# Packed keys and groups of 256 tokens in a gated cross-attention block on one Trainium2 core

### What is the reference?

```python
xn = layernorm(x)                       # no gain, no bias
Q, K, V = ((xn @ Wq.T + bq), (ctx @ Wk.T + bk), (ctx @ Wv.T + bv))   # each (1024, 16 heads, 16)
score  = einsum('thd,tgd->thg', Q, K)   # 16 x 16 per token
attn   = einsum('thg,tgd->thd', softmax(score), V)
x      = x + tanh(g_xattn) * (attn @ Wo.T + bo)
n      = layernorm(x)
h      = relu(quant8(n) @ ternary(w1).T)        # 256 -> 1024, per-token scale max|.|/127
x      = x + tanh(g_ffn) * (quant8(h) @ ternary(w2).T)   # 1024 -> 256
```

### Which lines change?

- Work goes in 4 groups of 256 tokens (two halves `s` of 128), one program without a loop, most tiles in rings of two. The hidden layer of group i-1 is interleaved with the attention of group i.
- The host lays x out three ways (by token for the statistics, by feature for the projection, by token for the residual) and the context two ways. The loads grow from 2 x 1 MB for x and 1 MB for the context to 3 x 1 MB and 2 x 1 MB.
- x goes into the projection unnormalised: Wq minus its column means (made once on the chip) takes the mean away, and ScalarE multiplies by 1/std when it reads q from PSUM. Biases are added by GpSimd.
- The keys of two tokens, one of each half, are packed into the 32 rows of one block without padding (`k_sb`), and the queries of the two tokens are block-diagonal (`q_pad`, zeros elsewhere). The scores are then 32 x 16 a pair, with no mask and no masked columns. v is treated the same way and needs no TensorE transpose.
- VectorE's 32 x 32 transposes write contiguously; TensorE reads the operands with a stride of 32 elements.
- The second normalisation is done by ScalarE (`centred`, `scaled`), the hidden layer is rounded by its store as bf16, and hmax, hb and hqT work on 1024 columns at a time.
- `keep_warm` stays only at the start (12 products).

The core of the diff:

```diff
-NQ = 4
-NC = 4
-NB = NQ * NC
-BW = 32
+NS = 4
+ST = 256
+STEP = 2 * H * 2 * HD // 2 + HD
...
-q_pad = sb("q_pad", [P, H, BW])
-k_pad = sb("k_pad", [P, H, BW])
-v_pad = sb("v_pad", [P, H, BW])
-q_t = sb("q_t", [P, BW, H])
-k_t = sb("k_t", [P, BW, H])
-v_t = sb("v_t", [P, BW, H])
-v_bd = sb("v_bd", [P, NB, 4 * HD])
+q_raw = ring("q_raw", [P, 2, D], 2)
+k_raw = ring("k_raw", [P, 2, D], 2)
+v_raw = ring("v_raw", [P, 2, D], 2)
+q_pad = ring("q_pad", [P, 2 * STEP], 2)
+v_pad = ring("v_pad", [P, 2 * STEP], 2)
+k_sb = ring("k_sb", [P, H, 2, HD], 2)
+q_t = ring("q_t", [P, 32, 32], 2)
+k_t = ring("k_t", [P, 16, 32], 2)
+v_t = ring("v_t", [P, 32, 32], 2)
+mx = ring("mx", [P, 32], 2)
...
-scores = ps_s[:, :, 0:NC * BW].rearrange("p q (c w) -> p q c w", c=NC)
+scores = ps_a[:, :, 0:128].rearrange("p q (u g) -> p q u g", g=H)
+pv_heads = ps_a[:, :, 128:256].rearrange("p j (r h) -> p h j r", h=H)
...
+def spread(tile):
+    halves = tile[:].rearrange("p (s n) -> p s n", s=2)[:, :, 0:512]
+    return halves.rearrange("p s (a e) -> p s a e", e=32)[:, :, :, 0:HD]
+def blocks(tile):
+    return tile[:, 0:1024].rearrange("p (a e) -> p a e", e=32)
...
-def block_of(tile, n, j):
-    return tile[:].rearrange("p (c j t) h -> p c j (t h)", c=NC, j=4)[:, n, j]
-def v_diag(j):
-    return v_bd[32 * j:32 * j + 32, :, :].rearrange("p (q c) (jj e) -> p c q jj e", q=NQ, jj=4)[:, :, :, j, :]
...
+    def query_bias(i):
+        if i == 0:
+            pool.wait_ge(ld_bq, 16)
+        if i <= 1:
+            pool.wait_ge(pads_ok, 4)
+        if i >= 2:
+            pool.wait_ge(q_t_ok, i - 1)
+        pool.wait_ge(q_raw_ok, 2 * (i + 1))
+        nc.gpsimd.tensor_tensor(
+            spread(q_pad[i % 2]),
+            q_raw[i % 2][:].rearrange("p s (h d) -> p s h d", h=H),
+            bq_sb[:].rearrange("p (h d) -> p h d", h=H).unsqueeze(1).to_broadcast([P, 2, H, HD]),
+            ALU.add).then_inc(q_pad_ok, 1)
...
+    def normalised(i):
+        pool.wait_ge(ex_ok, i + 1)
+        pool.wait_ge(rden_ok, i + 1)
+        nc.gpsimd.tensor_tensor(pn[i % 2][:], ex[i % 2][:], rden[i % 2][:].unsqueeze(2).to_broadcast([P, 32, H]),
+                                ALU.mult).then_inc(pn_ok, 1)
...
-            for j in range(4):
-                last = nc.scalar.activation(v_diag(j), v_blocks(j), ACT.Copy)
-            last.then_inc(v_bd_ok, 1)
-            nc.scalar.activation(ex[:], sc[:], ACT.Exp).then_inc(ex_ok, 1)
...
+    def queries(i):
+        act.wait_ge(q_mm, i + 1)
+        act.wait_ge(rstd1_ok, i + 1)
+        if i >= 2:
+            act.wait_ge(q_pad_ok, i - 1)
+        for s in range(2):
+            nc.scalar.activation(q_raw[i % 2][:, s, :], ps_q[:, s, :], ACT.Copy, scale=rstd1[i][:, s:s + 1]).then_inc(q_raw_ok, 1)
...
+    def centred(i):
+        act.wait_ge(mv2_ok, 2 * (i + 1))
+        act.wait_ge(x2_ok, i + 1)
+        for s in range(2):
+            nc.scalar.activation(u2[i % 2][:, s, :], x2[i % 2][:, s, :], ACT.Identity, bias=mv2[i % 2][:, s, 0:1], scale=-1.0).then_inc(u2_ok, 1)
+    def scaled(i):
+        act.wait_ge(cs2_ok, i + 1)
+        act.wait_ge(u2_ok, 2 * (i + 1))
+        if i >= 2:
+            act.wait_ge(xq_ok, i - 1)
+        for s in range(2):
+            nc.scalar.activation(y2[i % 2][:, s, :], u2[i % 2][:, s, :], ACT.Identity, bias=round_c[:], scale=cs2[i % 2][:, s:s + 1]).then_inc(y2_ok, 1)
...
+    def hidden(m, half):
+        act.wait_ge(hf_ok[half], m + 1)
+        if m >= 2:
+            act.wait_ge(hqT_mm[half], m - 1)
+        nc.scalar.activation(hb[m % 2][:, half, :].rearrange("p (b n) -> p b n", b=2), ps_h[half], ACT.Identity,
+                             bias=c128[:], scale=hf[m % 2][:, half:half + 1]).then_inc(hb_ok[half], 1)
+    def hidden_T(m, half):
+        act.wait_ge(hqT_mm[half], m + 1)
+        if m >= 2:
+            act.wait_ge(y_mm[half], m - 1)
+        nc.scalar.activation(hqT[m % 2][:, half], ps_hqT[half].rearrange("p (k t) -> p k t", k=FC), ACT.Relu,
+                             bias=m128[:]).then_inc(hqT_ok[half], 1)
...
-    def project(i, ps, lhs, w, part, done_sem):
-        for k in range(KC):
-            nc.tensor.matmul(ps, lhs[:, k, :], w[:, k, :], start=(k == 0), stop=False)
-        if isinstance(i, int) and i == 0:
-            pe.wait_ge(ld_b, 16)
-            nc.tensor.matmul(ps, ones[0:1, :], b_sb[0:1, part, :], start=False, stop=True).then_inc(done_sem, 1)
-        else:
-            if isinstance(i, int):
-                pe.wait_ge(b_rows_ok, 2)
-                pe.wait_ge(b_low_ok, 1)
-            nc.tensor.matmul(ps, ones_bf[:], bias_parts[:, part, :], start=False, stop=True).then_inc(done_sem, 1)
-    def weights_times_v(first, end):
-        for n in range(first, end):
-            last = nc.tensor.matmul(ps_pv[:, n * BW:(n + 1) * BW], v_bd[:, n, :], p_t[:, n, :], start=True, stop=True)
-        return last
-    def scores_of(first, end):
-        for n in range(first, end):
-            for j in range(4):
-                for q in range(NQ):
-                    r = slice(32 * q, 32 * q + 32)
-                    last = nc.tensor.matmul(ps_s[32 * j:32 * j + 32, q, n * BW:(n + 1) * BW],
-                                            block_of(q_t, n, j)[r], block_of(k_t, n, j)[r], start=True, stop=True)
-        return last
+    def project(ps, tokens, w, done):
+        for s in range(2):
+            for k in range(KC):
+                last = nc.tensor.matmul(ps[:, s, :], tokens[:, k, s, :], w[:, k, :], start=(k == 0), stop=(k == KC - 1))
+        last.then_inc(done, 1)
+    def column_means():
+        pe.wait_ge(consts_ok, 10)
+        pe.wait_ge(ld_wq, 16)
+        for k in range(KC):
+            last = nc.tensor.matmul(ps_mean, mean_of[:], wq_sb[:, k, :], start=(k == 0), stop=(k == KC - 1))
+        last.then_inc(mean_mm, 1)
...
+    def score(i):
+        pe.wait_ge(q_t_ok, i + 1)
+        pe.wait_ge(k_t_ok, i + 1)
+        if i >= 1:
+            pe.wait_ge(o_tm_ok, i)
+        for u in range(8):
+            for j in range(4):
+                for q in range(4):
+                    rows = slice(32 * q, 32 * q + 32)
+                    last = nc.tensor.matmul(ps_a[32 * j:32 * j + 32, q, 16 * u:16 * u + 16],
+                                            q_t[i % 2][rows, :, 4 * u + j], k_t[i % 2][rows, :, 4 * u + j],
+                                            start=True, stop=True)
+        last.then_inc(s_mm, 1)
+    def weights_times_v(i):
+        pe.wait_ge(p_t_ok, i + 1)
+        pe.wait_ge(v_t_ok, i + 1)
+        for q in range(4):
+            for s in range(2):
+                for u in range(4):
+                    for j in range(4):
+                        rows = slice(32 * j, 32 * j + 32)
+                        col = 128 + 16 * (2 * q + s)
+                        last = nc.tensor.matmul(ps_a[32 * u:32 * u + 32, j, col:col + 16],
+                                                v_t[i % 2][rows, :, 8 * q + 2 * u + s],
+                                                p_t[i % 2][rows, 4 * q + u, 16 * s:16 * s + 16],
+                                                start=True, stop=True)
+        last.then_inc(pv_mm, 1)
...
+    keep_warm(ps_a[:, 0, :], 12)
+    keys(0)
+    column_means()
+    queries(0)
+    values(0)
+    for i in range(NS):
+        score(i)
+        if i + 1 < NS:
+            keys(i + 1)
+        if i > 0:
+            tokens_T(i - 1)
+        if i + 1 < NS:
+            values(i + 1)
+        if i > 0:
+            hidden(i - 1, 0)
+            hidden(i - 1, 1)
+        weights_times_v(i)
+        if i > 0:
+            hidden_T(i - 1, 0)
+        if i + 1 < NS:
+            queries(i + 1)
+        attention_T(i)
+        if i > 0:
+            hidden_T(i - 1, 1)
+            feed(i - 1, 0)
+        outputs(i)
+        if i == 0:
+            weight_total()
+        if i > 0:
+            feed(i - 1, 1)
+    m = NS - 1
+    tokens_T(m)
+    hidden(m, 0)
+    hidden(m, 1)
+    hidden_T(m, 0)
+    feed(m, 0)
+    hidden_T(m, 1)
+    feed(m, 1)
...
+    def centre_weights():
+        dve.wait_ge(mean_mm, 1)
+        nc.vector.tensor_tensor(wq_c[:], wq_sb[:], ps_mean.unsqueeze(1).to_broadcast([P, KC, D]), ALU.subtract).then_inc(wq_ok, 1)
...
-            nc.vector.transpose(q_t[:].rearrange("p t h -> p h t"), q_pad[:]).then_inc(q_t_ok, 1)
+    def query_T(i):
+        dve.wait_ge(q_pad_ok, i + 1)
+        if i >= 2:
+            dve.wait_ge(s_mm, i - 1)
+        nc.vector.transpose(q_t[i % 2][:], blocks(q_pad[i % 2])).then_inc(q_t_ok, 1)
+    def key_T(i):
+        dve.wait_ge(k_sb_ok, i + 1)
+        if i >= 2:
+            dve.wait_ge(s_mm, i - 1)
+        nc.vector.transpose(k_t[i % 2][:], k_sb[i % 2][:].rearrange("p g s d -> p g (s d)")).then_inc(k_t_ok, 1)
...
-            nc.vector.tensor_reduce(mx[:], scores, AX.X, ALU.max).then_inc(mx_ok, 1)
+    def centred_scores(i):
+        dve.wait_ge(s_mm, i + 1)
+        nc.vector.tensor_reduce(mx[i % 2][:], scores, AX.X, ALU.max).then_inc(mx_ok, 1)
+        dve.wait_ge(mx_ok, i + 1)
```

(147 more changed lines are left out.)

1007 lines of the change are left out of this document (383 added, 624 removed).

### Where does the old version spend its time?

The page is one execution under the profiler, slowest core; times in us unless marked ns, Lnnn a source line. Parts: engine busy times, 40 slices in busy tenths (PEclk is TensorE's granted clock), DMA queues, the critical chain, the costliest instruction groups (busy, mean ns, idle before and its releaser), DMA issues. The chain is left out here.

```text
span 137.4 us, 4631 instructions
## 1 busy us (share of the span) xinstructions
PE 117.8 (86%) x1748; PEld 81.4 (59%) x1761; DVE 109.4 (80%) x252; ACT 78.2 (57%) x156; POOL 29.5 (21%) x61
## 2 busy tenths in 40 slices
PE   4979399999689999988898879987898897998972
PEld 1345376776547787666667656766576654754330
DVE  3674648779977879999999999999999998585611
ACT  0444449589456862695269427932893288257290
POOL 5200212155021230422043104410442007002000
PEclk9999959999955599999999999999999999999998
DMA  4977811011102001021102110211100200100101
GB/s 110 300 296 256 265 39 38 5 39 42 41 5 69 15 11 65 5 76 38 38 0 76 38 38 4 73 38 38 38 1 5 76 5 5 38 0 5 38 0 38
DMA packets 7547, 7.92 MB, mean 58 GB/s; under 512 B 813, under 2 KB 7213, under 8 KB 7534
## 3 DMA queue, kind: packets, MB, share of 16 engines
q1 hardware_dynamic: 7312, 7.47, 17.0%
q10 hardware_dynamic: 222, 0.27, 0.8%
HBM read 6.69 MB, written 1.05 MB: 56 GB/s over the span
## 5 line engine op out<-in xcount | busy, mean ns | idle before, releaser
L554 PE MATMUL bank<-p_t,v_bd 128*64 128x32 f32 x256 | 18.1, 226 | 4.0 <-DVE p_t L921 4.0
L554 PEld LDWEIGHTS bank<-p_t,v_bd 128*64 128x64 f32 x256 | 16.4, 140 | 7.4 <-DVE p_t L921 6.0
L525 PE MATMUL ps_s<-ones_bf 128*128 128x512 bf16 x43 | 13.0, 446 | 1.8 <-POOL round_c L325 1.8
L435 ACT ACTIVATE v_bd<-bank 32x256 f32<-32x256 f32 x32 | 12.0, 375 | 3.7 <-PE bank L652 3.4
L562 PEld LDWEIGHTS ps_s<-k_t,q_t 32*32 32x32 f32 x1024 | 10.3, 106 | 5.4 <-issue 5.2
L357 POOL TENSOR_TENSOR ve<-mv,eps_c 128x1 f32<-128x1 f32 x8 | 2.4, 303 | 50.3 <-DVE mv L833 45.0
L427 ACT ACTIVATE aT<-bank 128x256 f32<-128x256 f32 x8 | 3.1, 382 | 17.8 <-PE bank L644 17.8
L562 PE MATMUL ps_s<-k_t,q_t 32*32 32x32 f32 x1024 | 12.3, 206 | 0.0
L540 PE MATMUL bank<-wk_sb,ctx_sb 128*128 128x256 f32 x32 | 10.4, 455 | 2.1 <-ACT h_r L441 2.1
L669 PE MATMUL bank<-wo_sb,aT 128*128 128x256 f32 x32 | 9.9, 436 | 0.0
L540 PE MATMUL bank<-wq_sb,xnT 128*128 128x256 f32 x32 | 9.1, 408 | 0.7 <-ACT xnT L451 0.7
(11 more groups left out here) (105 smaller groups left out, 265.3 us busy)
## 6 DMA issues: line engine op xcount, KB each, us to landing
x_ln<-x_dram SPq DMA_DIRECT2D x8, 128.0 KB, 2.2
ctx_sb<-ctxT_dram SPq DMA_DIRECT2D x8, 128.0 KB, 2.1
w_f<-w1T_dram SPq DMA_DIRECT2D x1, 1024.0 KB, 7.5
x_r<-x_dram SPq DMA_DIRECT2D x8, 128.0 KB, 2.2
w_f<-w2T_dram SPq DMA_DIRECT2D x2, 512.0 KB, 6.3
out_dram<-o_sb SPq DMA_DIRECT2D x8, 128.0 KB, 1.7
wv_sb<-wvT_dram SPq DMA_DIRECT2D x1, 256.0 KB, 4.5
wk_sb<-wkT_dram SPq DMA_DIRECT2D x1, 256.0 KB, 4.7
```

The source lines that it names most:

```text
L435: last = nc.scalar.activation(v_diag(j), v_blocks(j), ACT.Copy)
L525: nc.tensor.matmul(ps_bank, ones_bf[:], ones_bf[:].unsqueeze(1).to_broadcast([P, 4, P]), start=True, stop=True)
L554: last = nc.tensor.matmul(ps_pv[:, n * BW:(n + 1) * BW], v_bd[:, n, :], p_t[:, n, :], start=True, stop=True)
```

### How long did it take before?

| | before |
|---|---|
| device time, median of 3 | 138.75 us |
| span of the profiled execution | 137.4 us |
| PE (TensorE products) busy | 117.8 us (86%), 1748 instructions |
| DVE (VectorE) busy | 109.4 us (80%), 252 |
| ACT (ScalarE) busy | 78.2 us (57%), 156 |
| POOL (GpSimd) busy | 29.5 us (21%), 61 |
| mean granted TensorE clock | 0.947 of full speed |
| HBM traffic | 6.69 MB read, 1.05 MB written |

### Faster or slower?

Change in run time: +2.8%.

The changed kernel takes 143.57 us (median of 4 runs, 141.62 to 145.95), the kernel before 138.78 us on the same chip: 1.0275 times the time, 95% interval 1.0165 to 1.0385. The interval lies above 1, so it is slower; whether by more than 2% is not settled. The predicted range of 114 to 139 us does not hold the measured time.

A forecast was written before the change was run, and what follows sets the result against it. VectorE, the bound at about 27 us per 256 tokens, would yield to TensorE at 24. Start 17 us, groups of 18, 28, 24 and 19 and a tail of 19 gave 125 us, 8 times in 10 between 114 and 139.

The forecast's parts named there:

- each burst of small products: TensorE's scores and weights times v: 256 records each a group, about 12 ns a record; weights times v 3.1 us for 4.5.
- VectorE would stop being the bound: VectorE's work per 256 tokens falls from about 27 to about 18 us, so it no longer sets the pace.
- The contiguous transposes: VectorE's transposes, mostly written contiguously: about 1.4 us per 1024 elements, 5.2 instead of 8.9 us a group.
- TensorE would be the bound at 24 us a group: TensorE, with scores, weights times v and projections, needs 24 us per 256 tokens and sets the pace.
- The four projections: TensorE's four projections keep about 9.5 us a group.
- The sum of the stages: Whole kernel: scores begin at about 17 us, groups of 18, 28, 24 and 19, a tail of 19: 125 us.
- The other side: Strided fp32 operands double the small records' price, 6 us more a group, and TensorE's clock halves in the tail: 150 us; slower 0.15.
- its slower case: The 150 us outcome, in which gaps let TensorE's clock halve in the tail and strided operands cost double; slower 0.15.

### Why was the prediction wrong?

**The main cause, and the step that failed.** The forecast gave each burst of small products 3.1 us of TensorE's time and put at nothing the time in which the engine would stop inside it. The changed kernel gives TensorE 1024 small products of 32 rows and 32 columns of the array (2048 records of product, as many of weight load), in eight bursts of 512 instructions. They take 24.5 us, as forecast, and inside them the engine stops for 20.0 us more. Its instructions come in blocks of 256; a burst uses a block up in 1.5 us, while in the stop looked at closely the next was there only about 3.3 us after the last block was begun, and all nine stops end 2.3 to 2.7 us after a 16 KB transfer on the instruction queue began. Together that is 44.5 of the 140.5 us of span. With each two of the small products made into one of 32 columns, with the columns, the number of results written and the order kept (half of the tokens then get values of other tokens, so it is a test and no cure), the stops fell to 1.3 us and the kernel took 122.75 us instead of 143.57, against 138.78 before. So the bursts are what made the kernel slower than the one before. How much of the 19.6 us that this gave back (142.2 to 122.6 by the means) is supply, how much the products' own 11.6 us, and how much the clock, these runs do not separate.

**The stops alone were not the whole loss.** With the bursts cut in two and larger products between the halves, the stops fell from 20.0 to about 4 us, and only 2.5 us came off the time (median 140.34 us; 142.2 to 139.7 by the means): the wait of TensorE for VectorE's rounded tokens rose from 7.3 to 13.1 us, since the projection that had covered it now stood between the halves, and projections went on at half clock. The stops are therefore not 20 us of loss by themselves; part of them covers waits that the chain of work from engine to engine has anyway.

**VectorE would stop being the bound: right.** Its work was forecast to fall from about 27 to 18 us per 256 tokens; in the third of the four groups it is 14.7, and over the run 69.1 instead of 109.4 us. The contiguous transposes are part of it: 1.25 us for 1024 elements, and 1.95 with the strided writes put back.

**TensorE would be the bound at 24 us a group: the wrong makeup.** The third group takes 26.3 us, 22.4 of them busy. The key and query projections in it run at half clock, 3.63 and 3.73 us where the value projection beside them takes 1.95, and the transposes of the attention rows take 0.99 for 0.60; that is 3.9 us of its busy time, so at full clock it has about 18.5 us of work, not 24. The four projections alone are 7.8 us at full clock where the forecast had 9.5. The forecast had over-counted the work by 5.5 us, and had nothing for the 3.9 us of half clock and the 3.9 us of stops in the bursts. In this group the errors leave 2.3 us, so that its 24 us came near by luck.

**The sum of the stages.** The forecast had 17 us to the first scores, groups of 18, 28, 24 and 19, and a tail of 19. The trace has 15.2, then 24.2, 28.1, 26.3 and 23.6, and 23.1, counted to the end of the span. The first and the last group and the tail make 14.9 us of the excess. The first group has 6.5 us of stops in its bursts for an excess of 6.2, and the last 4.0 for 4.6, but that the numbers match does not show the cause: with the bursts cut in two the first group lost all but 1.3 us of its stops and still took 25.0 us, and with half as many small products it took 18.9. In the tail, which has no bursts, it is the chain of one group handed from engine to engine, with TensorE at clock 0.64; with warming products there the tail took about 20 us instead of 23.1, so some 3 of its 4.1 us of excess are half clock. The start and the two groups in the middle add 0.6 us, and the remaining 3.1 lie between the span and the measured median, which the forecast did not have apart.

**The other side was named with the wrong mechanism.** The forecast saw slower as possible if strided fp32 reads doubled the price of the small products, at 150 us. They do not: the products took 12 ns a record, as forecast. With contiguous reads put back alone they took 20.9 us instead of 24.5, the stops grew from 20.0 to 23.1, and the kernel took 144.79 us. What stopped the engine was the number and density of instructions. In the kernel before it hardly showed, for two reasons that can be read from its code and trace: its scores came in two halves of 64 product records with larger products between them and its weights times v took 71 ns a record (18.1 us for 256), and TensorE ran four of its eight tiles in a loop, during which its trace has no transfer on the instruction queue from 56.6 to 105.9 us. The change wrote the loop out, which the forecast did not price; no run has the new layout in a loop.

**Clock and warming products.** The forecast let TensorE's clock fall only in its slower case; the mean granted clock fell from 0.947 to 0.771, after most warming products had gone with the change. Putting them back in the tail alone gave 141.9 us, in the tail and some waits 142.82 us, both within 0.3 us of the change by the means, with the stops still there. So the loss of the warming products is not the main cause.

### What carries over to other kernels?

Count TensorE's instructions, not only its columns: a packed layout that saves VectorE work but asks for many 32 x 32 products can be bound by their number. Where a burst must be dense, make the products wider and fewer, and compare an engine's idle time put down to "issue" with the count of its instructions and with the transfers on its instruction queue: gaps on an even grid, each ending about as long after such a transfer began, are its supply. Cutting a burst removes the gaps, but look first at what the work put between its parts was covering: here it had covered a wait, and little time came back.

### What did the runs show of the hardware?

- TensorE's instructions arrive in blocks of 256 (16 KB each on queue q8). At 6 ns an instruction the next block came too late by 0.9 to 2.5 us, and by 4.9 us once, while the loads ran at 356 to 385 GB/s. In all nine cases the engine went on 2.3 to 2.7 us after a transfer began. The gaps stood at the same counts of product records whatever the operands' stride was.
- A loop over four tiles of the kernel before ran with no transfer on q8 for 49 us (56.6 to 105.9 us).
- 144 added products in the bursts raised TensorE's busy time by 16.4 us and the kernel's by 3.5: work put into a supply gap costs a fraction of its own time.
- In one trace the granted clock fell to half after 8.30 us in which TensorE had been busy for 7.71, two bursts of small products among them, while in the kernel before it stayed at 1.00 with 13.4 of 16 us busy. Whether it was the 32 x 32 products or the 0.6 us of gap, no run separates.
- TensorE read fp32 operands of 32 and 16 elements with a stride of 128 bytes: 181 product records and their loads took 2.09 us, and 1.69 us with contiguous operands, both at clock 1.00. VectorE's transpose of 1024 elements took 1.25 us with contiguous and 1.95 us with strided writes. With both put back the kernel took 2.2 us more, and the intervals of the two kernels overlap.
